# Tail blocks of a routed two-layer network: first-layer weights from another place, and another order of the opening

**Profiler page.** The page is one execution under the profiler, slowest core; times in us unless marked ns, Lnnn a source line. Parts: engine busy times, 40 slices in busy tenths (PEclk is TensorE's granted clock), DMA queues, the critical chain, the costliest instruction groups (busy, mean ns, idle before and its releaser), DMA issues.

```text
span 403.2 us, 11427 instructions
## 1 busy us (share of the span) xinstructions
PE 357.8 (89%) x3213; PEld 338.7 (84%) x3213; DVE 296.0 (73%) x1358; ACT 261.4 (65%) x818; POOL 255.3 (63%) x375
## 2 busy tenths in 40 slices
PE   5898999999999999973979999999999899999950
PEld 5787888888888888863979999999899898999940
DVE  5456888888899999875607778776967686777850
ACT  7647888888888877653136666666576566766730
POOL 6312257776677777657605777767877676777770
PEclk9579999999999999995799999999999999999985
DMA  6244357588997987869577989988898898899000
GB/s 186 78 159 134 128 156 129 170 193 235 191 223 216 222 185 214 202 125 328 209 232 236 273 246 275 283 268 272 270 272 271 245 277 275 254 272 291 3 2 0
DMA packets 64589, 82.66 MB, mean 205 GB/s; under 512 B 7784, under 2 KB 48304, under 8 KB 64528
## 3 DMA queue, kind: packets, MB, share of 16 engines
q1 hardware_dynamic: 57520, 64.09, 58.2%
q0 software_dynamic: 7008, 17.84, 13.2%
HBM read 53.68 MB, written 29.07 MB: 205 GB/s over the span
## 4 chain that ended last, share of the span: by engine, by line
PE 74%; ACT 6%; DMA 6%; issue 5%; DVE 3%; POOL 1%; SPq 1%; POOLq 0%; DVEq 0%; ACTq 0%
PE bank L587 17%; PE bank L596 16%; DMA blk<-region 5%; PE bank L404 5%; PE bank L436 4%; PE bank L421 4%; PE bank L476 4%; PE bank L477 4%; PE bank L500 4%; PE bank L447 3%; ACT xhat L624 3%; PE bank L409 3%; PE bank L580 3%; PE bank L467 3%; PE bank L461 2%
## 5 line engine op out<-in xcount | busy, mean ns | idle before, releaser
L1227 POOL DMA_INDIRECT out<-o_b,blk x91 | 91.8, 1008 | 36.5 <-issue 31.6
L780 ACT ACTIVATE g<-bank,rec 128x128 f32<-128x128 f32 x364 | 103.3, 375 | 1.6 <-PE bank L596 1.6
L587 PE MATMUL bank<-ht,rec 128*128 128x128 f32 x728 | 96.6, 276 | 2.4 <-ACT g L780 1.4
L596 PE MATMUL bank<-w2t,g 128*128 (+1 forms) x728 | 96.1, 275 | 0.2 <-DVE y_b L1090 0.2
L587 PEld LDWEIGHTS bank<-ht,rec 128*128 128x128 f32 x728 | 88.4, 192 | 3.2 <-issue 2.0
L596 PEld LDWEIGHTS bank<-w2t,g 128*128 128x128 f32 x728 | 88.5, 192 | 0.4 <-issue 0.4
L1140 POOL DMA_INDIRECT region<-rows,slots x64 | 69.0, 1078 | 18.5 <-issue 15.9
L773 ACT ACTIVATE ht<-bank 128x128 f32<-128x128 f32 x91 | 25.2, 277 | 72.8 <-PE bank L580 72.8
L1085 DVE SCALAR_TENSOR_TENSOR y_b<-bank,blk,u_b 128x128 f32<-128x128 f32 x91 | 31.8, 350 | 39.7 <-DVE u_b L1074 23.5
L1218 POOL TENSOR_TENSOR f_b<-y_b,blk 128x128 f32<-128x128 f32 x91 | 42.2, 463 | 23.4 <-DVE y_b L1090 20.8
L1074 DVE TENSOR_SCALAR u_b<-b_rows,blk 128x128 f32 (+1 forms) x91 | 44.8, 493 | 11.2 <-issue 6.3
(11 more groups left out here) (169 smaller groups left out, 656.0 us busy)
## 6 DMA issues: line engine op xcount, KB each, us to landing
rec<-records SPq DMA_DIRECT2D x91, 258.0 KB, 4.2
blk<-region SPq DMA_DIRECT2D x91, 194.0 KB, 3.8
records<-w1b SPq DMA_DIRECT2D x56, 129.0 KB
x_in<-in_L_attn_out SPq DMA_DIRECT2D x16, 256.0 KB, 5.5
rows<-gate_rows_dram SPq DMA_DIRECT2D x16, 256.0 KB, 14.2
region<-blank SPq DMA_DIRECT2D x15, 194.0 KB
w_raw<-in_L_ffn_w SPq DMA_DIRECT2D x8, 256.0 KB, 4.4
out<-o_b,blk POOLq DMA_INDIRECT x91
```

Of the source, the lines that this page charges most:

```text
L587: last = mm(bank[1 + i % 2][:, j * P:(j + 1) * P], rec[:, i % CR, column(j):column(j) + P], ht[:, i % 2, :], start=True, stop=True)
L596: last = mm(bank[3 + i % 2][:, (j // 2) * P:(j // 2 + 1) * P], g[:, i % 2, j, :], w, start=(j % 2 == 0), stop=(j % 2 == 1))
L780: activation(g[:, i % 2, j, :], bank[1 + i % 2][:, j * P:(j + 1) * P], ACT.Gelu, bias=rec[:, i % CR, bias(j):bias(j) + 1]).then_inc(g_read ...
L1227: nc.gpsimd.indirect_dma_start(out_rows, bass.IndirectOffsetOnAxis(blk[:, i % BR, TOKEN:TOKEN + 1].bitcast(U32), 0), o_b[:, i % OR, :], No ...
```

**Timings so far.**

- time, median of 3 runs: 402.93 us (402.64 to 404.11)
- the profiled execution's own time: 405.25 us
- its span: 403.2 us
- PE busy: 357.8 us, 89%
- DVE, ACT, POOL busy: 296.0, 261.4, 255.3 us
- chain that ended last: PE 74%, ACT 6%, DMA 6%
- mean granted TensorE clock: 0.946

**Reference program.**

```python
h = layernorm(x) * (1 + ca) + sa
x = x + ga * retention(h)                 # chunked linear attention, 2 heads
h = layernorm(x) * (1 + cb) + sb
logits = h @ router_w.T                   # 8 experts
topk_logits, topk_idx = top_k(logits, 2)  # 2 experts for each token
probs = softmax(topk_logits)
mid = gelu(h @ w1[e].T + b1[e])           # 128 -> 256, erf form
y   = mid @ w2[e].T + b2[e]               # 256 -> 128
x = x + gb * sum(probs[e] * y[e] for the two experts)
```

**Change tried.** Blocks 0 to 27 take the first layer's weights and biases from `w1b`, which is in SBUF already, and load no records; the record ring serves blocks 28 to 90 alone. In PE's slots after slot 16, `ranks` stands ahead of `route_and_turn`; in DVE's slot 16, `places` stands ahead of the last `shift_of`. The second filler, between the table's transpose and the first block, has 8 matmuls in place of 24. PE turns block 1 ahead of block 0's first layer, and block 2 ahead of block 1's; ACT runs block 0's Gelus ahead of the copy of block 2's transpose.

```diff
                 def load_records(i):
                     n = min(4, BLOCKS - i)
-                    if i >= NP:
-                        which = load(ENGINE.SP, table_u[1:2, i - NP:i - NP + n], NP - 1)
+                    which = load(ENGINE.SP, table_u[1:2, i - NP:i - NP + n], NP - 1)
                     for k in range(n):
-                        j = i + k
-                        wait(sp, g_ready, 4 * (j - CR + 1))
-                        src = records[j, :, :] if i < NP else records[bass.ds(which[k], 1), :, :].rearrange("a p r -> p (a r)")
-                        sp.dma_start(rec[:, j % CR, :], src).then_inc(rec_loaded[j % CR], 16)
+                        m = i + k - NP
+                        if m >= CR:
+                            sp.wait_ge(g_ready, 4 * (i + k - CR + 1))
+                        sp.dma_start(rec[:, m % CR, :], records[bass.ds(which[k], 1), :, :].rearrange("a p r -> p (a r)")
+                                     ).then_inc(rec_loaded[m % CR], 16)
 
                 sp.wait_ge(records_stored, 16 * 2 * NP)
-                load_records(0)
-                load_records(4)
...
-                    if i + 8 < BLOCKS:
+                    if NP <= i + 8 < BLOCKS:
                         load_records(i + 8)
...
+                    if e is not None and s > B:
+                        ranks(e)
                     if c is not None:
                         route_and_turn(c)
-                    if e is not None:
+                    if e is not None and s <= B:
                         ranks(e)
...
                 turn(bank[0][0:32, 0:P], table[:], ident[:]).then_inc(table_turned, 1)
-                keep_busy(24)
+                keep_busy(8)
...
                 def first_layer(i):
                     pe.wait_ge(ht_ready, i + 1)
-                    pe.wait_ge(rec_loaded[i % CR], 16 * (i // CR + 1))
+                    if i >= NP:
+                        pe.wait_ge(rec_loaded[(i - NP) % CR], 16 * ((i - NP) // CR + 1))
                     wait(pe, g_ready, 4 * (i - 1))
                     for j in range(4):
-                        last = mm(bank[1 + i % 2][:, j * P:(j + 1) * P], rec[:, i % CR, column(j):column(j) + P],
-                                  ht[:, i % 2, :], start=True, stop=True)
+                        if i < NP:
+                            w = w1b[:, PAIRS[i][j // 2], j % 2 * P:(j % 2 + 1) * P]
+                        else:
+                            w = rec[:, (i - NP) % CR, column(j):column(j) + P]
+                        last = mm(bank[1 + i % 2][:, j * P:(j + 1) * P], w, ht[:, i % 2, :], start=True, stop=True)
                     last.then_inc(mid_made, 1)
...
-                for i in range(3):
-                    turn_block(i)
-                    if i < 2:
-                        first_layer(i)
+                turn_block(0)
+                for i in range(2):
+                    turn_block(i + 1)
+                    first_layer(i)
...
                 def hidden(i):
                     wait(act, y_made, i - 1)
-                    act.wait_ge(rec_loaded[i % CR], 16 * (i // CR + 1))
+                    if i >= NP:
+                        act.wait_ge(rec_loaded[(i - NP) % CR], 16 * ((i - NP) // CR + 1))
+                    else:
+                        act.wait_ge(small_ready, 1)
                     act.wait_ge(mid_made, i + 1)
                     for j in range(4):
+                        if i < NP:
+                            b = w1b[:, PAIRS[i][j // 2], F + j % 2:F + j % 2 + 1]
+                        else:
+                            b = rec[:, (i - NP) % CR, bias(j):bias(j) + 1]
                         activation(g[:, i % 2, j, :], bank[1 + i % 2][:, j * P:(j + 1) * P], ACT.Gelu,
-                                   bias=rec[:, i % CR, bias(j):bias(j) + 1]).then_inc(g_ready, 1)
-
-                for i in range(3):
+                                   bias=b).then_inc(g_ready, 1)
+
+                for i in range(2):
                     turned_block(i)
                 hidden(0)
+                turned_block(2)
...
+                    if b == B - 1:
+                        places(e)
                     if b is not None:
                         shift_of(b, 1)
-                    if e is not None:
+                    if e is not None and b != B - 1:
                         places(e)
```

**Estimate beforehand.** Limits in turn: GpSimd's scatters (with PE's filler), the blocks' PE-ACT start-up chain, then a nearly full PE. Gains 1.1 + 1.6 + 1.0 = 3.7 us gave 399.2, with clock risk 399.7 us, range 397.6 to 402.3.

**After the run.** Change in run time: -0.82%.

| | before | changed |
|---|---|---|
| time, median of 12 runs each | 403.35 us (401.28 to 405.46) | 399.87 us (398.73 to 402.67) |
| ratio, with its 95% interval | | 0.9918 (0.9891 to 0.9944) |
| the profiled execution's own time | 405.25 us | 401.07 us |

The changed kernel is faster by 3.5 us, between 2.3 and 4.4 us by the interval. The forecast was 399.7 us. A second set of 4 runs against 17 of before gave 0.9899 (0.9845 to 0.9953). A ratio is formed from the single runs without slow ones (over 1.5% above the fastest of their kernel), so it need not be the quotient of two medians.

What follows compares the result with a forecast made beforehand.

Steps and rivals of the forecast that it cites:

- The scatters: Ahead of block 0: batch 14's wait for its places falls from 1.40 to 0.30 us, 1.1 us off the path.
- The start-up: First blocks, the chain from PE to ACT and back: Gelus follow the first layer at once, estimated at 1.6 us.
- this risk: PE idles from about 201.5 to 204 us and the clock may fall; some taken in, 399.2 to 399.7 us.
- Its worst case: Idle PE drops to 1.2 GHz, sparse first blocks hold it some 8 us; costs up to 4 us, ends near 403.3.
- The records: Without the 28 loads, token loads no longer queue behind records that wait for Gelus; 1.0 us, from 220 to 240 us.
- The sum: Three gains over the kernel together, 3.7 us, to 399.2 us, before any allowance for the clock.
- what is won ahead reach the end: After the blocks' start-up PE is nearly full, so time won ahead of it reaches the end; no size given.

**Why the time came out where it was forecast, though two steps did not.**

**The main cause.** The largest piece of the gain that the runs show in every trace is that blocks 0 to 27 load no records. In the kernel before, SyncE's record loads waited for Gelus to free their buffers, token loads stood behind them, and PE waited for tokens. The chain of waits of the kernel before shows it: a Gelu ends, SyncE issues the record load that waited for it (L374), then the token load, which lands 3.99 us later, and PE transposes.

```profile
223.13 0.40 ACT g L780
...
223.54 0.33 SPq L374
...
224.38 3.99 DMA blk<-region
...
228.42 0.33 PE bank L580
```

With SBUF weights the second layers of blocks 0 to 27 take 53.08 us (53.09 in one trace) in place of 55.14, in all six traces without the early loads; it is 28 x 1.896 us, the pace of a PE that never waits. Put into the kernel before by itself, this part gave the same 53.08 us and a time of 401.96 against 403.47 us, ratio 0.9915 (0.9870 to 0.9959). With the loads put back into a kernel that had the rest of the change and a filler of 18 matmuls, the stretch was 54.50 us. Another cause would be that fewer bytes are moved and each token load lands faster. The traces do not favour it: from 200 to 262 us the median from issue to landing was 3.6 us before, 3.4 us in the kernel before with the SBUF weights alone and 3.9 us in the changed kernel.

**The scatters: as forecast.** Batch 14's scatters were to start 1.1 us sooner, as the wait of 1.40 us would shrink to the 0.30 us of scatters back to back. The last scatter now starts 16.99 us after the last `var_eps` of the first stage, against 18.06, and block 0's transpose 23.05 after it against 24.02: 0.97 us. With the old order of ranks and places put back, both returned (18.06 and 23.98). This is the second piece that every trace shows.

**The start-up: right in size, but not always had.** The forecast was 1.6 us, since block 0's Gelus no longer stand behind block 2's turn and copy. At a full clock the old order takes 6.02 us from block 0's transpose to its second layer (the opening) and the new one 4.28: 1.74 us. In the profiled execution of the changed kernel it took 6.46 us, 0.43 more than before: PE had waited 2.53 us for block 0, and the granted clock was 0.50 from 202 to 206 us. In a second trace of the same kernel PE waited 2.69 us, the clock stayed at 1.00 and the opening was 4.28 us, as it was with a filler of 18 matmuls in place of 8. So the half clock, and not the landing of the tokens, made it long; what decides whether the clock falls stays open, and how often it does was not measured. The prediction named this risk and took 0.5 us for it; where it strikes, it costs 6.46 - 4.28 = 2.18 us. Its worst case, some 8 us at 1.2 GHz through sparse first blocks and up to 4 us lost, did not come: PE was busy for all of 202 to 206 us, and from 208 us on the clock was 1.00 again.

**The records: the step that was mis-sized.** The forecast counted 1.0 us, from PE's idle time of 1.06 us between 220 and 240 us. The whole stretch from block 0 to block 28 gave 2.06 us. Two things were missed. First, idle time understates a wait. Where PE is shown idle for 0.67 us, the second layers of two neighbouring blocks start 229.49 - 226.69 = 2.80 us apart in place of 1.90, which is 0.90 us lost; at the other wait, 0.39 us idle, 0.61 us are lost. The busy time of a matmul includes a modelled end that runs into the gap. Second, three spacings outside that window are longer by 0.18, 0.23 and 0.14 us, where the profile shows no idle time of PE at all.

**The sum.** Counted by stretches at a full clock the three parts make 0.97 + 1.74 + 2.06 = 4.8 us, over the forecast 3.7. Measured were 3.5 us (2.3 to 4.4). Two losses stand against the gains. The fall of the clock cost 2.18 us in one trace of two, where 0.5 us had been taken for it. And the prediction had what is won ahead reach the end, while from block 28 to the last block the two traces of the changed kernel took 1.71 and 0.65 us longer than the one of before. From the last `var_eps` of the first stage to the last scatter to `out` the changed kernel is 0.9 us shorter than before where the clock fell, and 4.1 us where it did not. So the total agreed in good part by luck, as a gain sized too small stood against losses sized too small or at nothing; the forecast 399.7 us was closer to the 399.87 measured than its terms deserve.

**What stays open.** From block 28 to the last, all kernels do the same work, and the traces range from 119.4 to 122.8 us, mostly with PE's waits for tokens behind record loads. The changed kernel has 122.83 and 121.77, the kernel before 121.12; the two kernels that load early records have 121.12 and 119.39. One or two traces of each do not tell whether some of the gain is given back there.

**What to carry to other kernels.**

A load that waits for a free buffer stops every load behind it in the same issuing queue; data that is already in SBUF should not come through that queue. Count a wait by the spacing of what repeats, a block's second layer here, not by the idle column. A filler that is cut too short leaves the engine idle ahead of the work, and in one trace of two the clock then fell in the work. Letting it end when the data lands, not when the table is ready, costs nothing here; that it prevents the fall was not shown.

**What the runs showed of the hardware.**

The clock comes up and falls at different moments in executions of the same instructions. In the first stage, long before anything that the change touches, the timeline of PE has this row in the kernel before:

```profile
16.08 2.08 PE L436 MATMUL bank<-h_t 64*128 64x128 f32 x16 [0.46 <-ACT mix_w L682]
```

and these in the changed one:

```profile
10.42 1.12 PE L403 MATMUL bank<-ident,xhat 128*128 128x128 f32 x4 [0.55 <-ACT xhat L629]
...
16.07 1.25 PE L435 MATMUL bank<-h_t 64*128 64x128 f32 x16 [0.46 <-ACT mix_w L687]
...
18.56 0.60 PE L403 MATMUL bank<-ident,xhat 128*128 128x128 f32 x4
```

The same 16 entries take 2.08 and 1.25 us. Before, the clock was 0.50 from 16 to 24 us; in the changed kernel's trace it was up by about 16 us. By 31 us the same `var_eps` stands 3.3 us apart in the two traces, and the last one of the first stage still does. That is as much as the whole change, so two single traces must be compared from a mark behind it. The Trainium skill, "TensorE: Matmul & The Clock Gate", section "Part 1: The HAM clock gate", says that the window which the clock gate looks at runs freely and does not start over with the kernel, so that the stretch at half rate varies from run to run. The traces fit that: in the three whose clock was still 0.50 at 24 us, the last `var_eps` starts at 181.29 to 182.82 us, and in the five whose matmuls ran at the full rate by 20 us, at 177.92 to 178.84 us. (About 1.5 us of the 182.82 came later, between 128 and 139 us at a granted clock of 1.00, and have another cause.)

The granted clock of that early stretch cannot be read from its column alone: it shows 1.00 for 8 to 16 us in the changed kernel, while four transposes took 1.12 us at 10.42 and the same four of the next batch 0.60 us at 18.56.
